# Two-layer graph kernel: degrees summed as rows and carried to columns by small transfers, zero tests in halves, direct sums kept in DRAM

## The chip, the cores and the metric
The kernel runs on one core of a Trainium2 chip (trn2). The metric is the device time of one execution in microseconds (us); lower is better.

## What is computed
```python
# adj: 8192 x 8192 f32, sparse (0.2%) plus its diagonal; x: 8192 x 64
h = relu(layernorm(x))
deg = sum(adj, axis=1)                            # per node
x = x + concat([h, adj @ h / (deg + 1)]) @ W.T    # layer 0
h = relu(layernorm(x)); support = h @ weight      # layer 1
mask = adj != 0;  rank = cumsum(mask, axis=1);  deg = rank[:, -1:]
k = min(deg, 100);  pos = rank - (deg - k)
w = mask * where(pos > 0, 0.5 ** (k - pos), 0)
x = x + w @ support + bias
```
So each node takes its last 100 neighbours in order, each weighted by half of the next one's weight.

## The kernel before
The host hands adj over transposed and reversed in order. The kernel goes through it once, in 8 strips of 1024 nodes. A strip has 16 groups of 4 tiles of 128 neighbours x 1024 nodes, so a group is one load of 2 MB into one of four slots of `adj` (`load`, ScalarE's DMA queue). For group `n` (strip `s`, group `g`, tile `k`):

- VectorE makes the mask of tiles 1 to 3 (`masks`, L992) two groups ahead, and adds the group to `deg_acc` (`row_sums`, L1006) one group ahead; each strip starts the sum with a copy (L1003). ScalarE makes the mask of tile 0 (`find_zeros`, L704), two groups ahead.
- TensorE counts: `totals` (L428) adds the masks of the groups into `tot_ps`, ScalarE copies that to `before` (`fetch_before`, L695), and SP moves it by two small transfers into row 0 of the masks (`put_before`, L299). `rank` (L443) then gives each edge its place, in two chunks of 512 columns, and ScalarE's `relu` turns that into a weight code. `l0` (L459) is the f32 product of adj with h.
- Most groups are *stored*: the codes (uint8) go to DRAM (`store`), and are used in a tail when all supports are known. There `relu` has two forms: *whole* over 1024 columns, where tiles alternate between the PSUM banks `rank_ps` and `part_ps` (`whole_relu`), or in two halves in `rank_ps` alone. Group 0 of every strip has halves, as `part_ps` may still hold sums.
- The last groups of a strip (DIRECT_GROUPS: 0, 2, 4, 4, 6, 8, 10, 12 of 16, 46 in all) are *direct*: their supports are known, so the codes (in halves, into `w_direct`) are multiplied at once and summed in `part_ps` (`direct`, L486).

The work at the end of a strip is spread over the next one by tables (`end_at`, `early_at`): an entry `(g, k)` hangs a piece behind tile `k` of group `g`. The pieces that the change touches:

- `fold` (VectorE, g = 14) folds `deg_acc` into `deg_part`, 128 x 1024. `end_degree` (TensorE, (15, 2), L532) brings the degrees into columns: for each of 8 tiles, 128 columns of `deg_part` are the weights and a column of ones moves. The first three groups are summed by TensorE instead (`sums`, L470, all rows of `e1_ps` the same); their sums, copied by ScalarE to `pe_sums`, come in by L535 in strip 0. `degree` (VectorE, g = 15, L1030 and L1032) makes 1 / (deg + 1).
- `end_agg` (TensorE, (0, 0), L544) waits for that and multiplies adj @ h by its half of W. `x1_scale`, `x1_mix`, `x1_add` (VectorE, g = 0, 1, 2) make the new x; mean, variance and h1 follow up to g = 7. At (8, 1) come the transposes `end_h1t` (L501), at (8, 3) `end_support`, then ScalarE and VectorE split the supports in two f16 parts. `first_supports` (POOL) moves 4 small pieces of them.
- `partial_copy` (ScalarE, (0, 1), L748) copies the direct sums of the last strip out of `part_ps`. `end_own` (TensorE, (9, 2)) merges them (L561) with the new x, transposed by products with the identity (L565), and `own_copy` keeps the sum in `x_all`.
- POOL's queue loads `adj_v` for each strip once `rank_v` is ready (L404) and then serves `first_supports`.

In the tail, 82 stored groups are read back (SP's queue, 9 slots), decoded by VectorE and ScalarE (L1093, L879), and multiplied with the supports (L655) into `rank_ps` and `part_ps` in turn. The pieces of the last strip hang behind stored groups by `end_late`. After three groups of the next strip, `sums_out` (ScalarE one half, VectorE the other), `merge_parts` (L633) and `result` finish a strip. In the opening, ScalarE waits for both biases before the first `fetch_before`:
```python
            act.wait_ge(biases_ready, 2)
            fetch_before(0)
```

## Time and profile before
| | |
|---|---|
| median of 3 runs (lowest, highest) | 1161.72 us (1159.3, 1162.5) |
| the profiled execution | 1161.46 us |
| its span, first to last instruction | 1159.7 us |
| TensorE / VectorE / ScalarE busy | 97% / 85% / 78% |
| mean granted TensorE clock | 0.998 |
| moved by DMA | 363.07 MB, mean 313 GB/s |

Durations below come from the profiled execution. In a timeline or chain a row tells start, duration, engine, line, operation, output<-input. PE is TensorE's products, PEld its weight loads, DVE VectorE, ACT ScalarE; a q behind a name means the engine's sequencer or queue. An f32 product shows as two records.

### The profile page before, as it was taken

To read this page: it belongs to the slowest core of one execution; us is meant where nothing else is said; L and a number is where in the kernel's file an instruction comes from. 1 tells how busy PE (TensorE), PEld (TensorE's weight loads), DVE (VectorE), ACT (ScalarE), POOL (GpSimd) and SP (SyncE) were. 2 spreads that over 40 slices of the span, in tenths; PEclk is the share of its full clock that TensorE was granted. 3 is DMA by queue.
4 is the path that set the end of the run, shared out by engine and by line. 5 is a ranking of instruction groups with operands and counts; after the bars stand their busy time and mean duration, and the time that the engine had idled before them with its cause. 6 is when DMAs were issued, how large, how long until landed. Compare 5 with 4: busy or idle time off the path is not lost.

```text
span 1159.7 us, 18135 instructions
## 1 busy us (share of the span) xinstructions
PE 1119.9 (97%) x7101; PEld 466.9 (40%) x7101; DVE 985.0 (85%) x576; ACT 905.5 (78%) x1154; POOL 60.2 (5%) x84
## 2 busy tenths in 40 slices
PE   6899999999999999999999999999999999999998
PEld 2333433443334333433344344434443444444443
DVE  6899899989987998799878977897779868788775
ACT  3788688878887888788777877787878877796773
POOL 4000000100010001000000000000000000020000
PEclk9999999999999999999999999999999999999999
DMA  9899999989996999799877977797669762888871
GB/s 365 296 391 398 371 346 421 367 330 358 411 363 250 357 410 359 261 346 407 311 274 292 406 276 264 258 409 272 238 259 364 272 232 80 298 286 297 303 257 71
DMA packets 47523, 363.07 MB, mean 313 GB/s; under 512 B 7216, under 2 KB 8336, under 8 KB 31056
## 3 DMA queue, kind: packets, MB, share of 16 engines
q10 hardware_dynamic: 30384, 308.82, 69.4%
q1 hardware_dynamic: 14576, 49.03, 11.8%
q0 software_dynamic: 2480, 4.07, 1.1%
q8 instruction: 57, 0.93, 0.3%
q14 instruction: 26, 0.21, 0.0%
HBM read 315.72 MB, written 45.09 MB: 311 GB/s over the span
## 4 chain that ended last, share of the span: by engine, by line
PE 66%; DVE 17%; ACT 6%; DMA 4%; issue 4%; ACTq 1%; SPq 0%; DVEq 0%
PE l L459 23%; PE rank L443 11%; DVE deg_acc L1006 8%; PE tot L428 7%; DVE mask L992 6%; PE rank L655 6%; PE part L655 5%; PE part L486 5%; DMA mask<-before 3%; PE part L443 3%; ACT code L733 2%; ACT w_direct L728 2%; PE e L507 1%; PE e L532 1%; PE e L501 1%
## 5 line engine op out<-in xcount | busy, mean ns | idle before, releaser
L459 PE MATMUL l<-adj,h_all 128*64 128x512 f32 x2048 | 527.3, 595 | 11.5 <-DMA adj<-adj_t 10.2
L1006 DVE TENSOR_TENSOR deg_acc<-deg_acc,adj 128x4096 f32<-128x4096 f32 x117 | 517.0, 4419 | 0.0
L992 DVE TENSOR_SCALAR mask<-adj 128x3072 bf16<-128x3072 f32 x128 | 225.0, 1758 | 99.7 <-PE rank L443 85.4
L728 ACT ACTIVATE w_direct<-rank 128x512 int16<-128x512 f32 x276 | 160.3, 597 | 68.7 <-PE rank L443 64.7
L443 PE MATMUL rank<-mask,here 128*64 128x512 bf16 x944 | 182.4, 386 | 9.4 <-ACT w_direct L728 5.4
L733 ACT ACTIVATE code<-part 128x1024 uint8<-128x1024 f32 x148 | 151.2, 1021 | 37.5 <-PE part L443 36.9
L459 PEld LDWEIGHTS l<-adj,h_all 128*64 128x64 f32 x2048 | 145.1, 137 | 81.9 <-issue 20.6
L704 ACT ACTIVATE mask<-adj 128x1024 bf16<-128x1024 f32 x128 | 134.5, 1051 | 2.3 <-DMA adj<-adj_t 2.3
L733 ACT ACTIVATE code<-rank,rank_bias 128x1024 uint8<-128x1024 f32 (+1 forms) x90 | 93.2, 1038 | 40.4 <-PE rank L443 37.3
L443 PEld LDWEIGHTS rank<-mask,here 128*64 128x64 bf16 x944 | 52.8, 109 | 159.8 <-ACT code L733 58.6
L443 PE MATMUL part<-mask,here 128*64 128x512 bf16 x592 | 115.4, 385 | 0.6 <-ACT code L733 0.4
L733 ACT ACTIVATE code<-rank 128x1024 uint8<-128x1024 f32 (+1 forms) x122 | 103.8, 860 | 10.3 <-PE rank L443 10.0
L486 PE MATMUL part<-w_direct,support 128*64 128x512 bf16 x736 | 110.1, 379 | 0.0
L443 PE MATMUL rank<-mask,here_z 128*64 128x512 bf16 x512 | 98.7, 382 | 6.2 <-DMA mask<-before 4.0
L428 PE MATMUL tot<-mask,later 128*64 128x512 bf16 x768 | 104.2, 379 | 0.0
L695 ACT ACTIVATE before<-tot,before_bias 128x512 bf16<-128x512 f32 x128 | 88.9, 694 | 19.1 <-PE tot L428 15.5
L728 ACT ACTIVATE w_direct<-rank,rank_bias 128x512 int16<-128x512 f32 x92 | 61.8, 689 | 14.4 <-PE rank L443 11.8
L443 PEld LDWEIGHTS part<-mask,here 128*64 128x64 bf16 x592 | 33.8, 109 | 89.0 <-ACT code L733 50.0
L486 PEld LDWEIGHTS part<-w_direct,support 128*64 128x64 f16 x736 | 41.6, 110 | 63.9 <-issue 25.9
L879 ACT ACTIVATE adj<-adj 128x1536 int16<-128x1536 uint8 (+1 forms) x43 | 64.7, 1572 | 0.0
L1093 DVE TENSOR_SCALAR adj<-adj 128x2560 int16<-128x2560 uint8 (+1 forms) x43 | 63.3, 1520 | 0.0
L443 PEld LDWEIGHTS rank<-mask,here_z 128*64 128x64 bf16 x512 | 29.4, 110 | 81.9 <-issue 43.2
(159 smaller groups left out, 869.7 us busy)
## 6 DMA issues: line engine op xcount, KB each, us to landing
adj<-adj_t ACTq DMA_DIRECT2D x126, 2048.0 KB, 9.8
codes<-code ACTq DMA_DIRECT2D x82, 512.0 KB, 11.2
adj<-codes SPq DMA_DIRECT2D x45, 512.0 KB, 5.2
mask<-codes SPq DMA_DIRECT2D x18, 512.0 KB, 5.1
code<-codes SPq DMA_DIRECT2D x10, 512.0 KB, 5.0
deg_acc<-codes SPq DMA_DIRECT2D x9, 512.0 KB, 4.9
adj<-adj_t SPq DMA_DIRECT2D x2, 2048.0 KB, 11.4
mask<-before SPq DMA_DIRECT2D x256, 4.0 KB
```

Of the source, the lines that this page charges most:

```text
L428: ins = nc.tensor.matmul(tot_ps[halves[c], :], matrix[:, tiles - 1 - tau:2 * tiles - 1 - tau], mask[:, n % RING, k, chunks[c]], start=tau ...
L443: ins = nc.tensor.matmul(bank[rows, chunks[c]], matrix[:, rows], mask[:, n % RING, k, chunks[c]], start=True, stop=True, skip_group_check= ...
L459: ins = nc.tensor.matmul(l0_ps[halves[c], :], h_all[:, place(tau), :], adj[:, n % SLOTS, cols], start=tau == 0, stop=True, skip_group_chec ...
L486: ins = nc.tensor.matmul(part_ps[rows, chunks[c]], support[:, place(tau), rows], w_direct[:, t % 2, chunks[c]], start=opening, stop=True, ...
L655: ins = nc.tensor.matmul(o_ps[s % 2][c], support[:, place(g * GROUP + k), :], w[:, k * STRIP + c * CHUNK:k * STRIP + (c + 1) * CHUNK], sta ...
L695: nc.scalar.activation(before[:, n % RING, :], tot_ps[:], ACT.Identity, bias=before_bias[:, 0:1]).then_inc(before_ready, 1)
L704: nc.scalar.activation(mask[:, n % RING, OWN_TILE, :], adj[:, n % SLOTS, OWN_TILE * STRIP:(OWN_TILE + 1) * STRIP], ACT.Abs_reciprocal_sqrt ...
L728: nc.scalar.activation(w_direct[:, k % 2, cols].bitcast(I16), rank_ps[:, cols], ACT.Relu, bias=bias, scale=CODE_UNIT).then_inc(relu_done, 1)
L733: nc.scalar.activation(code[:, stored_index(n) % RING, k, cols], bank[:, cols], ACT.Relu, bias=bias).then_inc(relu_done, 1)
L879: nc.scalar.activation(code_rooms[slot][1][:, cols], code_rooms[slot][0][:, cols], ACT.Copy, scale=CODE_UNIT).then_inc(dec_act, 1)
L992: nc.vector.tensor_scalar(mask[:, n % RING, OWN_TILE + 1:, :].rearrange("p k i -> p (k i)"), adj[:, n % SLOTS, (OWN_TILE + 1) * STRIP:], 0 ...
L1006: nc.vector.tensor_tensor(deg_acc[:], deg_acc[:], adj[:, n % SLOTS, :], ALU.add).then_inc(deg_added, 1)
```

## The change
Degrees are summed as rows: ones are the weights and `deg_part` moves, onto the TensorE sums of strip 0. ScalarE copies the rows, POOL carries them into columns of `st` by 8 transfers of 128 elements a strip. Group 0 has whole relus from tile 2 on; the copy of the direct sums goes in halves between the relus; the zero test goes in halves where relus do. The direct sums of strips 1 to 6 are stored in DRAM and read back in the tail, where VectorE adds them to the sums. The linear part and x are added early (g = 14). `degree` moves to g = 1, in the tail behind decode 3. The first `fetch_before` waits for one bias.
```diff
-    def whole_relu(n):
-        return n % groups > 0 and not is_direct(n)
+    def whole_relu(n, k):
+        return (n % groups > 0 or k >= 2) and not is_direct(n)
...
+    def bank_of(n, k):
+        return k % 2 if whole_relu(n, k) else 0
...
+            def degree_columns(e):                                # POOL
+                pool.wait_ge(deg_copied, e + 1)
+                for t in range(TILES):
+                    half, part = divmod(t, TILES // 2)
+                    row = feat_t[F * half:F * half + 1, part * P:(part + 1) * P]
+                    pool.dma_start(st[:, 9, place(t):place(t) + 1], row.rearrange("o (p x) -> o p x", x=1)).then_inc(deg_in, 16)
...
                 pool.dma_start(adj_v[:], rows_t[s]).then_inc(adj_v_in, 16)
                 if s:
+                    degree_columns(s - 1)
+                if s > 1:
+                    pool.wait_ge(part_ready, s - 1)
+                    pool.dma_start(partials[s - 1], partial_t[:]).then_inc(partial_out, 16)
+                if s:
                     first_supports(s - 1)
+            degree_columns(strips - 1)
...
+            for s in range(1, strips - 1):
+                pool.dma_start(partial_rooms[s], partials[s]).then_inc(partial_in, 16)
             first_supports(strips - 1)
...
-                if whole_relu(n) and k == 1 and n // groups > 1:      # rank, TensorE
+                if n % groups == 0 and k == 3 and c == 0 and n // groups > 1:
                     pe.wait_ge(part_ready, n // groups - 1)
...
-                else:                                              # end_degree
-                    pe.wait_ge(pe_sums_ready, 1)
-                for t in range(TILES):
-                    col = deg_ps[:, place(t):place(t) + 1]
-                    ins = nc.tensor.matmul(col, deg_part[:, t * P:(t + 1) * P], ones[:, 0:1],
-                                           start=True, stop=True, skip_group_check=True)
-                    if e == 0:
-                        ins = nc.tensor.matmul(col, pe_sums[:, in_half(t)], half_ones[:, t // 4:t // 4 + 1],
-                                               start=False, stop=True, skip_group_check=True)
+                for c in range(2):
+                    ins = nc.tensor.matmul(e1_ps[halves[c], :], ones[:], deg_part[:, chunks[c]], start=e > 0, stop=True,
+                                           skip_group_check=True)
...
-                pe.wait_ge(r_ready, e + 1)                         # end_agg
+                pe.wait_ge(deg_copied, e + 1)
...
-                if e:                                              # end_own
-                    pe.wait_ge(part_ready, e)
-                    for c in range(2):
-                        nc.tensor.matmul(e0_ps[halves[c], :], merge[:], partial_t[:, chunks[c]],
-                                         start=True, stop=True, skip_group_check=True)
-                for t in range(0, TILES, 2):
-                    both = t_a[:, t:t + 2, :].rearrange("p t f -> p (t f)")
-                    ins = nc.tensor.matmul(e0_ps[:, in_pair(t)], both, ident[:], start=e == 0, stop=True,
-                                           skip_group_check=True)
-                ins.then_inc(own_ps, 1)
+                transposes(t_a).then_inc(own_ps, 1)
...
                 for c in range(2):                                 # merge_parts
+                    pe.wait_ge(o_dve, 2 * s + c + 1)
+                    ins = nc.tensor.matmul(e1_ps[halves[c], :], merge[:], feat_o[c], start=True, stop=True)
...
+            def find_half(n, c):                                   # ScalarE
+                tile_free(n)
+                ins = zeros_in(n, c * CHUNK, (c + 1) * CHUNK)
+                if c == 1:
+                    ins.then_inc(zeros_ready, 1)
...
+                act.wait_ge(deg_in, 128 * (e + 1))                 # h1t_copy
...
+            def degree_copy(e):                                    # at (15, 2)
+                act.wait_ge(deg_done, e + 1)
+                nc.scalar.activation(feat_t[:], e1_ps[:], ACT.Copy).then_inc(deg_copied, 1)
...
-            act.wait_ge(biases_ready, 2)                           # opening
+            act.wait_ge(biases_ready, 1)
             fetch_before(0)
...
             piece_std(2)
+            act.wait_ge(biases_ready, 2)
...
                     relu(n, k, 0)
+                    if k == 0 and n + 2 < total and n and not whole_relu(n, 0):
+                        find_half(n + 2, 0)
+                    if g == 0 and k == 1 and s > 1:
+                        partial_copy(s - 1, 0)
                     relu(n, k, 1)
+                    if g == 0 and k == 1 and s > 1:
+                        partial_copy(s - 1, 1)
                     if k == 0 and n + 2 < total and n:
-                        find_zeros(n + 2)
+                        if whole_relu(n, 0):
+                            find_zeros(n + 2)
+                        else:
+                            find_half(n + 2, 1)
...
             def degree(e):                                         # VectorE
-                dve.wait_ge(deg_done, e + 1)
+                dve.wait_ge(deg_in, 128 * (e + 1))
...
+            def lin_x(e):
+                dve.wait_ge(lin_done, e + 1)
+                if e:
+                    dve.wait_ge(lo_done, e)
+                step(nc.vector.tensor_tensor(t_b[:], e0_ps[:].rearrange("p (t f) -> p t f", f=F), x_all[:, own(e), :], ALU.add))
...
-            end_at = {0: [x1_scale], 1: [x1_mix], 2: [x1_add], 3: [x1_mean], 4: [x1_centre], 5: [x1_squares], 6: [x1_var], 7: [h1_part],
+            end_at = {1: [degree, x1_scale], 2: [x1_add], 3: [x1_mean], 4: [x1_centre], 5: [x1_squares], 6: [x1_var], 7: [h1_part],
...
-                if g == groups - 1:
-                    degree(s)
...
                 if g == groups - 2:
+                    lin_x(s)
                     fold(s)
...
-            end_late = {1: [x1_scale, x1_mix, x1_add, x1_mean, x1_centre, x1_squares, x1_var], 5: [h1_part], 9: [residue]}
+            end_late = {3: [degree, x1_scale, x1_add, x1_mean, x1_centre, x1_squares, x1_var], 5: [h1_part], 9: [residue]}
...
+                for c in range(2):                                 # sums_out, VectorE alone
+                    sums = rank_ps[:, chunks[c]] if s % 2 == 0 else part_ps[:, chunks[c]]
+                    if s:
+                        ins = nc.vector.tensor_tensor(feat_o[c], sums, partial_rooms[s][:, chunks[c]], ALU.add)
+                    else:
+                        ins = nc.vector.tensor_copy(feat_o[c], sums)
+                    ins.then_inc(o_dve, 1)
```

## Rows read from the trace of the kernel before

**Rows 1.** The page, busy time of each engine.
```profile
PE 1119.9 (97%) x7101; PEld 466.9 (40%) x7101; DVE 985.0 (85%) x576; ACT 905.5 (78%) x1154; POOL 60.2 (5%) x84
```

**Rows 2.** Chain of waits, 596 to 625 us; start us, us, what.
```profile
608.26 1.88 PE e L532 x16
...
615.13 0.86 PE l L459 x4
...
616.84 0.72 ACT partial_t L748
```

**Rows 3.** Timeline of this boundary; brackets: idle before, releaser.
```profile
606.12 2.03 POOL L404 DMA_DIRECT2D adj_v<-rows_t  x1 [38.79 <-DVE rank_v L1025]
...
610.18 0.17 DVE L1030 TENSOR_SCALAR st<-e 128x8 f32<-128x8 f32 x1 [2.15 <-PE e L532]
...
610.58 0.60 ACT L728 ACTIVATE w_direct<-rank 128x512 int16<-128x512 f32 x1 [2.02 <-PE rank L443]
...
611.66 1.76 DVE L992 TENSOR_SCALAR mask<-adj 128x3072 bf16<-128x3072 f32 x1 [1.08 <-PE rank L443]
...
613.34 4.42 DVE L1006 TENSOR_TENSOR deg_acc<-deg_acc,adj 128x4096 f32<-128x4096 f32 x1
...
619.89 1.76 DVE L992 TENSOR_SCALAR mask<-adj 128x3072 bf16<-128x3072 f32 x1 [1.53 <-PE rank L443]
```

**Rows 4.** Busy time, strip 2; last: granted clock, DMA share, GB/s.
```profile
264.00:313.00 49.00, 48.02 (x308) 17.86 (x306) 48.31 (x27) 43.03 (x50) 0.00 (x0) 1.00 0.95 380
```

**Rows 5.** One line, L501 (transposes), what ended its idle time.
```profile
  DVE t_c L1076: 7.6, 9
```

**Rows 6.** Timeline, end of strip 0.
```profile
137.53 0.38 PE L532 MATMUL e<-ones,deg_part 128*128 128x1 f32 x2
...
141.86 1.92 PE L459 MATMUL l<-adj,h_all 128*64 128x512 f32 x4
```

**Rows 7.** Busy time by stretch, end of strip 0; granted clock after POOL.
```profile
142.00:144.00 2.00, 2.00 (x9) 0.47 (x7) 0.00 (x0) 0.00 (x0) 0.00 (x0) 0.50 0.45 181
```

**Rows 8.** POOL issues and landing times of support_v, then out_t.
```profile
L358 POOL DMA_DIRECT2D support_v<-support x32: 504/511/2054, 217.2 to 1018.0; - x32
...
DMA to landing us min/median/max: 3.3/5.1/7.3
...
L410 POOL DMA_DIRECT2D out_t<-t_a x4: 542/1224/1224, 1032.9 to 1152.5; - x4
```

**Rows 9.** Timeline of a direct group, strip 5.
```profile
719.24 0.69 ACT L728 ACTIVATE w_direct<-rank,rank_bias 128x512 int16<-128x512 f32 x1 [0.33 <-PE rank L443]
...
719.83 1.05 ACT L704 ACTIVATE mask<-adj 128x1024 bf16<-128x1024 f32 x1
...
720.75 0.60 PE L486 MATMUL part<-w_direct,support 128*64 128x512 bf16 x4
720.78 1.75 ACT L728 ACTIVATE w_direct<-rank 128x512 int16<-128x512 f32 x3
...
721.42 0.41 PE L443 MATMUL rank<-mask,here 128*64 128x512 bf16 x2
```

**Rows 10.** Chain of waits, 684 to 701 us, direct groups.
```profile
684.17 1.77 DVE mask L992
...
692.17 1.77 DVE mask L992
```

**Rows 11.** Chain of waits, 625 to 740 us, pieces of strip 5.
```profile
667.70 0.59 PE e L501 x4
...
681.55 1.09 PE e L565 x8
```

**Rows 12.** Timeline of the opening.
```profile
29.30 0.62 PE L443 MATMUL rank<-mask,here_z 128*64 128x512 bf16 x4 [1.00 <-DMA mask<-before]
```

**Rows 13.** Timeline, VectorE at the start of the tail.
```profile
990.86 0.69 DVE L1041 TENSOR_TENSOR t_a<-e,st 128x512 f32<-128x512 f32 x1 [1.72 <-PE e L544]
...
996.21 4.49 DVE L1093 TENSOR_SCALAR adj<-adj 128x4096 int16<-128x4096 uint8 x2
```

More of the change, by code:

```diff
@@ L277, in build_program @@
         assert len(code_rooms) == CODE_SLOTS
+        h_flat = h_all[:].rearrange("p t f -> p (t f)")
+        partial_rooms = [None] + [h_flat[:, q * STRIP:(q + 1) * STRIP] for q in range(4)]
+        partial_rooms.append(adj_flat[:, 15 * words:16 * words])
+        partial_rooms.append(w_direct[:].rearrange("p a c -> p (a c)").bitcast(F32))
+        partial_rooms.append(partial_t[:])
+        assert len(partial_rooms) == strips
         by_dve = [m not in ACT_DECODES for m in range(stored_total)]
@@ L380, in _ @@
             nc.gpsimd.nop().then_inc(consts, 1)
-            for matrix in (w1, w2, wn, ident, half_ones, support_v):
+            for matrix in (w1, w2, wn, ident, support_v):
                 link(nc.gpsimd.memset(matrix[:], 0.0))
             diagonal(ident[:], 1.0, 0)
-            for half in range(2):
-                link(nc.gpsimd.memset(half_ones[halves[half], half:half + 1], 1.0))
             link(nc.gpsimd.memset(merge[:], 0.0))
@@ L437, in rank @@
                     pe.wait_ge(relu_done, relus(*last_in_bank(n, k, c)))
-                if whole_relu(n) and k == 1 and n // groups > 1:
+                if n % groups == 0 and k == 3 and c == 0 and n // groups > 1:
                     pe.wait_ge(part_ready, n // groups - 1)
-                bank = part_ps if whole_relu(n) and k % 2 else rank_ps
+                bank = part_ps if bank_of(n, k) else rank_ps
                 matrix = here_z if k == OWN_TILE else here
@@ L696, in fetch_before, with zeros_in, tile_free @@
                                      ).then_inc(before_ready, 1)
-            def find_zeros(n):
+            def zeros_in(n, first, last):
+                own_tile = adj[:, n % SLOTS, OWN_TILE * STRIP + first:OWN_TILE * STRIP + last]
+                return nc.scalar.activation(mask[:, n % RING, OWN_TILE, first:last], own_tile, ACT.Abs_reciprocal_sqrt,
+                                            scale=ZERO_SCALE, bias=ZERO_BIAS)
+            def tile_free(n):
                 act.wait_ge(adj_in[n % SLOTS], 16 * (n // SLOTS + 1))
@@ L731, in relu @@
                     bias = rank_bias[:, 0:1] if k == OWN_TILE else 0.0
-                    bank = part_ps if whole and k % 2 else rank_ps
+                    bank = part_ps if bank_of(n, k) else rank_ps
                     nc.scalar.activation(code[:, stored_index(n) % RING, k, cols], bank[:, cols], ACT.Relu, bias=bias
@@ L883, in _ @@
                         part(e_last)
-                if s and m - code_start[s] == 2:
-                    sums_out(s - 1)
-            sums_out(strips - 1)
         @block.vector
```

81 lines of the change are left out of this document (39 added, 42 removed).

## The prediction

> **What bounds the kernel now.** The page first: TensorE is busy nearly the whole span, VectorE and ScalarE have some air [rows 1]. The profiled execution took 1161.46 us with a span of 1159.7; the median of the runs is 1161.72, so a sum against the one stands for the other. A difference of 0.3% (3.5 us) is about what a measurement can tell.
>
> The chain of waits through the boundary of strips 4 and 5 comes next [rows 2]: nearly every piece is TensorE's, and a piece of ScalarE, such as the copy of the direct sums, stands there only where a rank product waits for it. What is taken off TensorE there comes off the span, unless VectorE takes over. The timeline says whether it can [rows 3]: around the boundary VectorE itself waits for TensorE (2.15 us for the degree products, then 1.08 and 1.53 us before its masks). Later in a strip it is different: from 264 to 313 us VectorE is busy 48.31 of 49 us and the DMA engines 95% [rows 4], and the transposes of the new h (L501) wait for VectorE, 7.6 us in all in 9 places [rows 5]. So a strip has three parts: boundary and direct groups belong to TensorE, groups 1 to 8 of strips 1 to 5 end with VectorE, and the tail alternates.
>
> **Part by part.**
>
> *Degrees as rows.* Eight pairs of weight loads and one-column products take 1.88 us of the chain [rows 2]. They become two f32 products of 512 columns into the two column halves; four such records (one tile of l0) take 0.86 us [rows 2]. With the start of the block that is 0.95 us less, in strips 1 to 6: 5.7 us. In strip 0 the block also holds the products of the TensorE sums: it starts at 137.53, and l0 follows at 141.86, so it takes about 4 us, and that l0 takes 1.92 us, twice as long as usual [rows 6]; the granted clock from 142 to 144 us is 0.50, the 1.2 GHz level, after these one-column products [rows 7]. The new block takes about 0.95 us at the 2.4 GHz level, which frees 3.0 + 1.7 us. But the added VectorE piece (x plus linear part, one operation as long as x1_scale's 0.69 us, before the fold) delays the masks there, whose next reader has no slack: 0.7 us back. Net 4.0.
>
> *What the rows cost elsewhere.* ScalarE copies 128x512 (0.60 us) right behind the products; ScalarE idles 2.02 us there now [rows 3], and behind the copy wait only the relus of tile 3, which TensorE reads after 1.3 us of other work. The aggregate products then wait for this copy, no longer for VectorE. POOL issues eight transfers of 128 elements of 4 bytes. Ahead in its queue stands the load of adj_v (2.03 us [rows 3]), done by then; behind it the partial store, the support rows (needed 80 us later) and, in the last strip, six reloads. A POOL issue takes 0.51 us in the median, but 2.03 beside VectorE's copy [rows 3, 8]. Copy done at 609.9 (in times of strip 5), eight issues and one VectorE mask of 1.76 us: the last is issued by 615.5. The support rows land 5.1 us after issue in the median, 7.3 at worst [rows 8]: 620.4, at worst 622.8. VectorE asks for them in group 1 after mask and addition (1.76 + 4.42 [rows 3]): the mask now starts at 619.89 and will start 1.6 us earlier, so it asks at 624.4. Hidden, with 2 to 4 us to spare. Their cost is then nil on the path; the new wait has x1_scale and the following masks behind it.
>
> *VectorE's order.* In groups 1 to 8 it has the degree's two small operations (0.17 us the first [rows 3]; 0.45 for both with their waits, an estimate) and the scaling that was in group 0, but no longer x1_mix (equal). Strips 1 to 5 have no slack by group 8: +0.45 x 5 = +2.2 us. Behind group 9, where TensorE gets faster, VectorE will lag by some tenths: +0.5.
>
> *Group 0 of a strip.* Tiles 2 and 3 become whole relus in alternating banks, and the copy of the direct sums is interleaved in halves. Now ScalarE's copy stands on the chain with 0.72 us [rows 2], and the relus and the `before` fetch queued behind it follow there. Laid out anew, product by product (a tile of l0 0.86, a rank pair 0.22, totals 0.86, with ScalarE's relus of 0.60 and 1.02 and half copies of 0.6 beside them), group 0 ends 0.6 us earlier: 6 x 0.6, and 0.4 in strip 1: 4.0. The third tile's bank needs the copy finished; it is by 617.5, the product asks at 618.2.
>
> *Zeros in halves.* In a direct group the whole zero test (1.05 us [rows 9]) stands between the relus of tile 0 and tile 1; the relu starts at 720.78, the product that needs its bank at 721.42, although TensorE was free at 720.75 + 0.43 [rows 9]: 0.24 us per group. Half a test fits into ScalarE's 0.33 us hole before the second relu; a half costs 0.60 (the 512-column relu without bias) to 0.69 (with it) [rows 3, 9]. The relu then starts about 0.3 us earlier and the stall goes. Check by sum: 4 x 0.86 (l0) + 8 x 0.22 (rank) + 0.86 (totals) + 4 x 0.43 (direct) = 7.8 against the 8.00 from mask to mask [rows 2, 10]. 44 of the 46 direct groups test zeros: 44 x 0.23 = 10.1 us, at least nil (if halves cost what they free).
>
> *Own rows.* The two merges go (two pairs of f32 records of 512 columns, 0.86 like a tile of l0 [rows 2]), and four transposes (0.59) replace eight records of products with the identity (1.09) [rows 11]: 1.36 us in strips 2 to 7, 0.5 in strip 1: 8.7.
>
> *Direct sums via DRAM.* Six stores of 512 KB beside the adj loads of groups 0 and 1, and as many reloads beside the code loads; nobody waits for them, but small transfers beside them land later: +1.0, from nil to 3.
>
> *Opening.* `before` is no longer held by the rank bias. The first rank product now waits 1.00 us for it [rows 12]: -1.0, at worst nil, as VectorE's pieces of h are near the path there.
>
> *Tail.* The last degree and own blocks save 0.95 + 1.4. But VectorE's chain to h1 now stands behind decode 3 and waits for the columns. It starts at 990.86 and ends at 996.2, with decodes 3 and 5 (2.2 us each) behind it [rows 13]. New: copy at 988.5, eight issues with a decode beside them until 993.3, landing (3.3 us, the least of [rows 8], as little else loads) 996.6, then 0.45 + 4.75 us: 1001.8. Decode 5 (2.2 us) ends at 1004.1 where TensorE wants it near 1000.5. Decode 6 follows behind h1's last operations at about 1007. Net of both savings, the ninth stored group starts 2.0 us later than now: +2.0. By a landing at best (2 us) this would be +0.8, at worst (7.3) +6. By the Trainium skill (DMA: Bandwidth & Descriptors, Anatomy of one DMA) a POOL transfer has a fixed cost of some 2.0 us, by which the tail loses about 1.3 us less; every landing in this trace is longer than that, so the sum stays by the rows. At the very end two additions of 0.69 us run one after the other, where two engines copied side by side, and the merges start as before: +0.7.
>
> Sum: 5.7 + 4.0 + 4.0 + 10.1 + 8.7 + 1.0 = 33.5 saved; 2.2 + 0.5 + 1.0 + 2.0 + 0.7 = 6.4 lost. 1161.46 - 27.1 = 1134.4, say 1134.
>
> **Rivals.**
> A. *Halves save nothing*: each ScalarE operation carries its own start, two halves 1.2 to 1.4 us against 1.05, and the stall stays. Against it: ScalarE's hole of 0.33. 1134 + 10 = 1144.
> B. *VectorE takes the boundary gains back*: its lag in groups 1 to 8 is not reset by the wait of 1.53 us, or DMA at 95% holds the loads. Then the degree, group-0 and own savings of strips 1 to 5 are lost (5 x 1.55 + 4.6 = 12): 1146. For it speaks the stretch of [rows 4]; against it stand the waits of [rows 3].
> C. *The columns come late: slower.* One mechanism: 128 separate elements cost POOL what adj_v's 128 rows do (2.03 us instead of 0.51), or queue behind adj packets. Issues then end at 626.2, landing at 630.7, and VectorE asks at 624.4: 6.3 us late. In strips 1 to 5 that reaches TensorE in full (31), in 6 and 7 in part (7), in the tail about 10: 1134 + 48 = 1182. It turns the sign from about 4 us of lateness. Against it: out_t's 128 rows were issued in 0.54 us at the least [rows 8], and adj_v's long issue lay beside the copy. The Trainium skill (DMA: Bandwidth & Descriptors, Specifications) wants at least 512 bytes for line rate and says that smaller ones are read, modified and written, which speaks for C; no row here has such elements going out of one partition into 128.
> D. *The change doesn't do what it says*: the half tests or whole relus bring no different order in the queues. This is within A.
>
> **Chances.** Forecast 0.62, A 0.13, B 0.15, C 0.10, half of it past its turning point. Faster: 0.62 + 0.13 + 0.15 + 0.04 = 0.94; slower 0.04; within 0.3%: 0.02. The forecast's own bounds (direct 6 to 11, tail 0.8 to 6, contention 0 to 3, the DVE terms) give 1128 to 1142; the range reaches to A and B and leaves out C: 1127 to 1149.
>
> **What would show it.** Degree block near 1.0 us with granted clock 1.0 behind strip 0; direct groups 7.75 to 7.8 us from mask to mask; group 0 of a strip about 7.5 instead of 8.1; no wait of the degree operation in strips 1 to 7, but one of some 5 us in the tail; POOL issues of 0.51 us. Wrong if VectorE idles on the columns inside a strip (C), if the rank products still wait for `w_direct` in every direct group (A), or if L501's wait grows by more than 0.5 us per strip (B).

## The result and the profile after

The changed kernel takes 1149.06 us (median of 4 runs, 1148.1 to 1150.15) against 1162.11 (4 runs, 1159.3 to 1163.4) for the kernel before in the same comparison: ratio 0.9894 [0.9871, 0.9917], 12 to 13 us faster. Measured again beside other kernels it took 1147.37 against 1161.8, ratio 0.9875 [0.9857, 0.9893]. The forecast was 1134, so less than half of the expected 27 us arrived, and 1149.06 lies just outside the range. The profiled execution took 1149.93 us, its span is 1148.2 (before 1159.7).

The page of the profile: TensorE is busy 23.6 us less than in [rows 1], and the span shrank by 11.5 only. POOL's busy time, nearly twice that of before, is its issues.
```profile
PE 1096.3 (95%) x6929; PEld 445.9 (39%) x6929; DVE 988.3 (86%) x584; ACT 908.9 (79%) x1195; POOL 110.8 (10%) x157
```

**Where the time went.** The timeline's first rank product of each strip, and the first product of the tail, cut the span into marks (us):

| | before | after | forecast | measured |
|---|---|---|---|---|
| strip 1 starts | 143.99 | 139.78 | -5.0 | -4.2 |
| strips 1 to 7 | 847.3 | 827.8 | -25.75 | -19.4 |
| tail to end of span | 168.5 | 180.6 | +3.65 | +12.1 |

The forecast's column sorts the terms of its sum by these marks. So strips 1 to 7 fall short by 6.3, the tail by 8.5 and the start by 0.8. The start is the least certain row: in another profile of the same changed kernel (e9) strip 1 starts at 136.18, and in e1, whose strip 0 is that of the kernel before, at 142.09.

The chain of waits of the changed kernel at the boundary of strips 4 and 5. Columns as in [rows 2].
```profile
596.88 0.86 PE e L557 x4
...
597.95 0.86 PE l L487 x4
...
606.05 0.86 PE l L487 x4
...
614.99 1.12 ACT code L759
```
The degree block is 0.86 us instead of 1.88, the ScalarE copy of the direct sums has left the chain. The timeline of the same boundary, VectorE and the new pieces; columns as in [rows 3]:
```profile
597.79 0.60 ACT L800 ACTIVATE feat_t<-e 128x512 f32<-128x512 f32 x1 [0.61 <-PE e L557]
...
598.68 5.51 POOL L374 DMA_DIRECT2D st<-feat_t  x8 [1.19 <-ACT feat_t L800]
...
607.24 1.76 DVE L1023 TENSOR_SCALAR mask<-adj 128x3072 bf16<-128x3072 f32 x1 [2.00 <-PE part L471]
...
613.25 0.17 DVE L1061 TENSOR_SCALAR st<-st 128x8 f32<-128x8 f32 x1
...
614.35 1.75 DVE L1023 TENSOR_SCALAR mask<-adj 128x3072 bf16<-128x3072 f32 x1
```
The degree operation (L1061) starts without any idle time before it: the columns are there. The air is in the wrong place. VectorE idles 2.00 us before the mask at 607.24, which waits for TensorE's last rank product of group 0 (tile 3), and is then busy without a break.

The timeline of the changed kernel at the start of the tail, which strip 7's columns reach late:
```profile
965.21 0.60 ACT L800 ACTIVATE feat_t<-e 128x512 f32<-128x512 f32 x1 [0.60 <-PE e L557]
...
966.10 6.25 POOL L374 DMA_DIRECT2D st<-feat_t  x8 [38.91 <-ACT feat_t L800]
966.23 2.29 DVE L1125 TENSOR_SCALAR adj<-adj 128x4096 int16<-128x4096 uint8 x1 [1.81 <-DMA adj<-codes]
...
976.59 0.17 DVE L1061 TENSOR_SCALAR st<-st 128x8 f32<-128x8 f32 x1 [8.06 <-DMA st<-feat_t]
...
981.72 2.29 DVE L1125 TENSOR_SCALAR adj<-adj 128x4096 int16<-128x4096 uint8 x1
...
984.06 5.20 PE L666 MATMUL rank<-adj,support 128*128 128x512 bf16 x16 [5.79 <-DVE adj L1125]
```
Eight issues take 6.25 us, the columns are in 10.7 us after the copy, VectorE idles 8.06 us, and its next decode (981.72) keeps TensorE idle for 5.79 us. The stretches of this window: engines' busy time, then granted clock, DMA share, GB/s.
```profile
967.00:978.00 11.00, 9.35 (x45) 3.81 (x44) 2.78 (x5) 8.62 (x5) 8.49 (x14) 1.00 1.02 374
978.00:984.00 6.00, 0.28 (x2) 0.00 (x0) 5.79 (x9) 2.16 (x3) 0.00 (x0) 0.70 1.03 417
984.00:990.00 6.00, 5.94 (x23) 2.67 (x24) 5.90 (x9) 1.06 (x2) 0.00 (x0) 0.73 0.87 317
```
TensorE resumes with a granted clock of 0.73, between the levels of 1.2 and 2.4 GHz, so part of the stretch ran at 1.2: the wait costs more than its own length. The 16 products of 984.06 take 5.20 us; from 972.87, at a clock of 1.00, 24 such products took 5.41, so 16 would take 3.6, an estimate, and the lower clock cost some 1.6 us.

**The end of the span.** What POOL does there is something the prediction did not look at. The instructions of the program's last line, kernel before (duration in ns, three times the same as there is one, then its start in us):
```profile
L120 POOLq DRAIN  x1: 4551/4551/4551, 1154.9 to 1154.9; - x1
...
L120 SPq DRAIN  x1: 7/7/7, 1158.6 to 1158.6; - x1
```
and of the changed kernel:
```profile
L123 POOLq DRAIN  x1: 10104/10104/10104, 1137.8 to 1137.8; - x1
...
L123 SPq DRAIN  x1: 7/7/7, 1142.0 to 1142.0; - x1
```
The output has landed when SP's DRAIN starts: 1158.6 before, 1142.0 after. POOL's own DRAIN ends at 1159.5 and at 1147.9, so it holds the span by 0.9 us before and by 5.9 after.

### The profile page after: what moved, and what is told of

Same layout as the page of the kernel before. It is cut to its first block, busy times and chain, and to the rows that moved or that the text cites. A ratio compares the mean times of both kernels' runs of the same rounds, so it can differ in the third digit from the quotient of the medians.

```text
span 1148.2 us, 17886 instructions
## 1 busy us (share of the span) xinstructions
PE 1096.3 (95%) x6929; PEld 445.9 (39%) x6929; DVE 988.3 (86%) x584; ACT 908.9 (79%) x1195; POOL 110.8 (10%) x157
## 3 DMA queue, kind: packets, MB, share of 16 engines
q1 hardware_dynamic: 14576, 49.03, 11.8%
## 4 chain that ended last, share of the span: by engine, by line
PE 66%; DVE 18%; ACT 5%; DMA 5%; issue 3%; ACTq 1%; POOL 0%; SPq 0%; DVEq 0%; POOLq 0%
PE l L487 24%; PE rank L471 11%; DVE deg_acc L1037 8%; PE tot L456 7%; PE part L514 6%; PE rank L666 5%; PE part L666 5%; DVE mask L1023 5%; DMA mask<-before 3%; PE part L471 3%; ACT code L759 2%; PE e L535 2%; ACT w_direct L754 1%; PE e L529 1%; ACT mask L711 1%
## 5 line engine op out<-in xcount | busy, mean ns | idle before, releaser
L759 ACT ACTIVATE code<-part 128x1024 uint8<-128x1024 f32 x156 | 159.4, 1022 | 33.7 <-PE part L471 32.8
L471 PE MATMUL rank<-mask,here 128*64 128x512 bf16 x912 | 176.1, 386 | 9.1 <-ACT w_direct L754 4.7
L711 ACT ACTIVATE mask<-adj 128x512 bf16<-128x512 f32 (+1 forms) x179 | 145.3, 812 | 2.0 <-DMA adj<-adj_t 2.0
L471 PE MATMUL part<-mask,here 128*64 128x512 bf16 x624 | 120.7, 384 | 0.6 <-ACT code L759 0.4
L759 ACT ACTIVATE code<-rank 128x1024 uint8<-128x1024 f32 (+1 forms) x98 | 93.7, 956 | 10.8 <-PE rank L471 10.7
L913 ACT ACTIVATE adj<-adj 128x1536 int16<-128x1536 uint8 (+1 forms) x43 | 65.9, 1574 | 12.1 <-DMA adj<-codes 8.2
L366 POOL DMA_DIRECT2D support_v<-support x32 | 24.1, 760 | 508.5 <-ACT support L812 508.5
## 6 DMA issues: line engine op xcount, KB each, us to landing
adj<-adj_t ACTq DMA_DIRECT2D x126, 2048.0 KB, 10.1
codes<-code ACTq DMA_DIRECT2D x82, 512.0 KB, 11.5
```

The source lines that it names most:

```text
L471: ins = nc.tensor.matmul(bank[rows, chunks[c]], matrix[:, rows], mask[:, n % RING, k, chunks[c]], start=True, stop=True, skip_group_check= ...
L711: return nc.scalar.activation(mask[:, n % RING, OWN_TILE, first:last], own_tile, ACT.Abs_reciprocal_sqrt, scale=ZERO_SCALE, bias=ZERO_BIAS)
L759: nc.scalar.activation(code[:, stored_index(n) % RING, k, cols], bank[:, cols], ACT.Relu, bias=bias).then_inc(relu_done, 1)
L913: nc.scalar.activation(code_rooms[slot][1][:, cols], code_rooms[slot][0][:, cols], ACT.Copy, scale=CODE_UNIT).then_inc(dec_act, 1)
```

## The experiments

The theory after the first look was that three things ate the gain: POOL's eight transfers per strip (late in the tail, and a longer DRAIN), VectorE's order in groups 0 to 8, and zero tests that were no stall in half of the groups. Rivals were contention by the DRAM traffic, the reloads in POOL's queue, and a cost of the transfers inside the strips. Strip and tail figures below are from the profiled executions, by the marks of the table above.

**e1: the transfers alone, on the kernel before.** Eight transfers of 128 elements a strip into a scratch tile, at the place where the change has its own; extra work that nobody reads.
```diff
+            def extra(e):
+                pool.wait_ge(deg_done, e + 1)
+                for t in range(TILES):
+                    row = ident[0:1, 0:P]
+                    pool.dma_start(scratch[0:P, e * TILES + t:e * TILES + t + 1], row.rearrange("o (p x) -> o p x", x=1)
+                                   ).then_inc(extra_in, 16)
...
                 if s:
+                    extra(s - 1)
                     first_supports(s - 1)
+            extra(strips - 1)
             first_supports(strips - 1)
```


> The kernel before, with 64 more POOL transfers of 128 elements (8 a strip, behind the degree products; a constant row into a scratch tile that nobody waits for until the end). Theory D: POOL's last instruction, a DRAIN, grows with the number of transfers POOL has issued: 55 transfers before took 4.551 us, 131 in the changed kernel 10.104, so 0.53 + 0.0731 each. Here 119: 9.2 us, and the span grows by about 4.7 us through the end alone; within the strips nothing moves. Rival by bytes (4.07 MB and 10.40 MB): the drain stays at 4.6 us and the time within 1 us. Rival by packets (2480 and 6256; here 4528): 7.6 us. If the transfers cost something inside a strip (port, DMA engines), the start of the tail moves by more than 1 us.

Measured: 1165.11 against 1160.0, ratio 1.004 [1.0024, 1.0056]. Nothing moved inside the strips (the tail starts at 989.83, before 991.25), and the whole loss is in POOL's DRAIN:
```profile
L120 POOLq DRAIN  x1: 9777/9777/9777, 1153.5 to 1153.5; - x1
```
64 transfers more made it 5.2 us longer. The expected 9.2 us came from a line through 55 and 131 transfers and was 0.6 short; growing with bytes or with packets would have given 4.6 or 7.6. A line through the kernel before (55, 4.55 us) and e11 below (39, 3.24 us) has 0.0817 us per transfer and gives 9.8 for 119. So eight small transfers a strip do cost 5 us, but at the end of the program: that is a term by itself, not the late columns of rival C.

**e2: two transfers instead of eight, on POOL.** ScalarE's copy permutes the row, so that a transfer carries four elements to each partition; VectorE's degree operation reads them back in order (that line and the semaphore counts are not shown).
```diff
-                for t in range(TILES):
-                    half, part = divmod(t, TILES // 2)
-                    row = feat_t[F * half:F * half + 1, part * P:(part + 1) * P]
-                    pool.dma_start(st[:, 9, place(t):place(t) + 1], row.rearrange("o (p x) -> o p x", x=1)).then_inc(deg_in, 16)
+                for half in range(2):
+                    row = feat_t[F * half:F * half + 1, :]
+                    pool.dma_start(st[:, 9, half * 4:half * 4 + 4], row.rearrange("o (p t) -> o p t", t=4)).then_inc(deg_in, 16)
...
-                nc.scalar.activation(feat_t[:], e1_ps[:], ACT.Copy).then_inc(deg_copied, 1)
+                nc.scalar.activation(feat_t[:].rearrange("q (p t) -> q t p", t=4), e1_ps[:].rearrange("q (t p) -> q t p", t=4), ACT.Copy
+                                     ).then_inc(deg_copied, 1)
```


> The changed kernel, with the columns carried by 2 POOL transfers a strip of 16 bytes per partition instead of 8 of 4 bytes. By D: 83 transfers, drain 6.6 us, 3.5 us off the end. By packets (4720): 7.8 us; by bytes: 10.1, as it was. In the tail VectorE now waits 8.06 us for the columns; 6 issues of 0.78 us less bring them about 4.7 us earlier, so the wait falls to 3 to 4 us, TensorE's gap of 6.16 us in front of stored group 5 to about 1.5. Together about 8 us faster than the changed kernel: 1141. If the columns' landing is set by the DMA engines (share 1.02 there) and not by the issues, the wait stays above 6 us and the time near 1145.

Measured: 1141.99, ratio 0.984 [0.9809, 0.9872]. 83 POOL transfers, DRAIN 6.84 us. From the start of the tail, its sixth stored group (5, from 0) starts at 13.29 (10.77 before, 16.47 with the change) and group 9 at 23.43 (21.68 and 27.30). VectorE's wait for the columns falls from 8.06 to 5.86 us, not to the expected 3 to 4: the two transfers still land 5.9 and 5.7 us after their issue. So fewer transfers are a part of the cure in the tail, not all of it.

**e3: the two transfers on SP's queue.** As e2, but the issuing engine is SP: behind `put_before` in group 15, in the tail behind the seventh read.
```diff
                     put_before(n + 2)
+                if g == groups - 1 and s < strips - 1:
+                    degree_columns(s)
...
                 elif 7 <= m < CODE_SLOTS:
+                    if m == 7:
+                        degree_columns(strips - 1)
```


> The same 2 transfers a strip, issued by SP's queue (in the tail ahead of code load 7). By D: 67 POOL transfers, drain 5.4 us, 4.7 us off the end. Columns land 2 to 3 us after ScalarE's copy: VectorE's wait in the tail under 2 us, no gap in front of group 5 beyond 1 us. Strips unchanged, as the degree was not waited for there. 10 to 11 us faster than the changed kernel: 1138 to 1139. Rival: what delays the tail is the saturated DMA; then only the drain's 4.7 us come: 1144.

Measured: 1135.7, ratio 0.9783 [0.9757, 0.9809]: 13 us below the change, with the degrees still as rows. The timeline of e3 at the start of the tail:
```profile
962.21 1.09 ACT L800 ACTIVATE feat_t<-e 128x512 f32<-128x512 f32 x1 [0.60 <-PE e L557]
...
963.33 1.18 SPq L315 DMA_DIRECT2D st<-feat_t  x2
...
967.14 0.18 DVE L1062 TENSOR_SCALAR st<-st 128x8 f32<-128x8 f32 x1 [1.98 <-DMA st<-feat_t]
...
972.28 2.29 DVE L1127 TENSOR_SCALAR adj<-adj 128x4096 int16<-128x4096 uint8 x1
```
VectorE waits 1.98 us instead of 8.06. Groups 5 and 9 start 10.51 and 19.77 us into the tail, both earlier than before the change, and the last support product ends at 161.0 (162.0 before, 168.5 with the change). From the start of the tail to the end of the span it is 168.4 us against the change's 180.6: 4.6 of these 12.2 are the DRAIN, the rest the columns. The strips are not quite unchanged: 2 to 7 are 0.2 to 0.5 us longer each than in the change, 1.7 in all, and in e2 likewise, so it is not the queue. Both have ScalarE's longer copy (1.09 us against 0.60); that this is the cause was not tried. POOL's DRAIN, with 67 transfers:
```profile
L123 POOLq DRAIN  x1: 5531/5531/5531, 1127.7 to 1127.7; - x1
```
Issue and landing of the columns, changed kernel, then e3 (issue in ns, minimum, median, maximum; then landing in us):
```profile
L374 POOL DMA_DIRECT2D st<-feat_t x64: 537/537/2543, 139.8 to 971.8; - x64
...
DMA to landing us min/median/max: 2.0/6.1/7.5
```
```profile
L315 SPq DMA_DIRECT2D st<-feat_t x16: 537/578/1306, 135.0 to 963.9; - x16
...
DMA to landing us min/median/max: 2.0/2.1/12.6
```
The median landing on SP is a third of POOL's with eight transfers; e2's two on POOL landed in 3.9 us in the median, so number and queue both count. SP's maximum of 12.6 us, at the boundary of strips 0 and 1, was hidden here and matters in e4. By the Trainium skill (DMA: Bandwidth & Descriptors, Anatomy of one DMA) a transfer of POOL's has a fixed cost of about 2.0 us; POOL's minimum agrees, its median does not, and SP's median comes near the same figure. POOL's longest issue, 2.54 us against 0.54, stood beside VectorE's decode of 966.23. The Trainium skill (SBUF — State Buffer, two separate sides) tells of such a pair: while VectorE runs an operation in a mode that takes both of its ports, POOL can't write the descriptors of its transfers, and transfers from the queues of ScalarE and SP are free of that. That the decode ran in such a mode is not shown here; POOL's long issue beside it agrees, and SP's longest issue is 1.31.

**e4: VectorE's degree chain in group 0.** On e3. It should use the idle 2.00 us before the mask of group 0, and be out of the way in groups 1 and 2.
```diff
-            end_at = {1: [degree, x1_scale], 2: [x1_add], 3: [x1_mean], 4: [x1_centre], 5: [x1_squares], 6: [x1_var], 7: [h1_part],
+            end_at = {0: [degree, x1_scale, x1_add], 3: [x1_mean], 4: [x1_centre], 5: [x1_squares], 6: [x1_var], 7: [h1_part],
```


> As e3, and degree, x1_scale and x1_add go back into group 0, where VectorE idles 2.0 us before the mask of group 1. Theory V: in strips 1 to 5 groups 1 to 8 are paced by VectorE, whose work there grew: the mask of group 2 starts 1.2 us after TensorE's group, 0.34 before the change. Taking the two degree operations (0.45), x1_scale and x1_add (0.7 each) out shortens groups 1 to 8 by 0.85 to 1.5 us a strip: 4 to 7 us below e3, 1132 to 1134. Rival: the loads (DMA share 0.95 there) pace these groups: under 1 us below e3.

Measured: 1135.07 (1129.94 to 1138.46), ratio 0.9773 [0.9731, 0.9815]. Not told apart from e3 by its median, and its strips say why. Strips 2 to 5 are 0.8, 1.4, 1.3 and 0.5 us shorter than in e3, strip 1 is 5.1 us longer. VectorE's timeline of e4 there:
```profile
138.19 4.42 DVE L1038 TENSOR_TENSOR deg_acc<-deg_acc,adj 128x4096 f32<-128x4096 f32 x1
148.71 0.17 DVE L1062 TENSOR_SCALAR st<-st 128x8 f32<-128x8 f32 x1 [6.10 <-DMA st<-feat_t]
```
One landing took 11.8 us, at a DMA share of 0.97 from 137 to 149 us, and everything behind the degree waited: that is rival C's lateness, at the boundary of strips 0 and 1, once VectorE asks a group earlier. The four runs lie in two pairs (1138.46 and 1138.16, 1131.97 and 1129.94), and the profile is of the first; that the late landing is missing in the second pair is likely, not shown.

**e5: group 0 in halves again.**
```diff
-        return (n % groups > 0 or k >= 2) and not is_direct(n)
+        return n % groups > 0 and not is_direct(n)
...
-                if n % groups == 0 and k == 3 and c == 0 and n // groups > 1:
+                if n % groups == 1 and k == 1 and c == 0 and n // groups > 1:
```


> The changed kernel with group 0 of a strip in halves again (all relus there in one bank). Theory V: in strips 1 to 5 the mask of group 1 is what counts, and the new order brought it only 0.13 us forward (8.07 us behind the start of group 0 before, 7.94 now) while TensorE gained 0.47. So undoing it costs 0.5 us in strips 6 and 7 and 0.1 in the others: 1 to 1.5 us slower than the changed kernel's 1149.1, and group 0 back at 8.1 us. Rival, the forecast's own count: 0.47 to 0.6 in six strips and 0.4 in one, 3 to 4 us slower.

Measured: 1148.57 against 1160.25, ratio 0.9895 [0.9872, 0.9919]. The lengths of strips 2 to 5 are those of the change to 0.1 us, 6 and 7 are 0.1 and 0.5 longer. Of the last, 0.2 is strip 7's last group, which is longer in e6, e7 and e8 as well, so it is not the relus'. Group 0 comes back to 7.9 us only, not to the expected 8.1: the whole relus are half of its gain (8.1 before, 7.7 with the change). In strips 2 to 5 the groups 1 to 8 give the 0.2 us back (53.2 instead of 53.4). So whole relus are worth some 0.3 us in strips 6 and 7 and at most 0.5 in strips 1 to 7. The copy in halves stays in e5, so the other half of group 0's gain was not tried by itself.

**e6: whole zero tests again.**
```diff
                     relu(n, k, 0)
-                    if k == 0 and n + 2 < total and n and not whole_relu(n, 0):
-                        find_half(n + 2, 0)
...
                     if k == 0 and n + 2 < total and n:
-                        if whole_relu(n, 0):
-                            find_zeros(n + 2)
-                        else:
-                            find_half(n + 2, 1)
+                        find_zeros(n + 2)
```


> The changed kernel with the zero test whole again. Theory: only direct groups in which TensorE had a hole gained, those without an end piece (8.0 to 7.8 us), 22 of them: 22 x 0.24 = 5.3 us slower, with the groups at 8.5 and 9.0 us unmoved. Rival, the forecast's count of 44: 10 us slower.

Measured: 1151.37, ratio 0.9921 [0.9895, 0.9948]. Strips 1 to 7 take 832.8 us instead of 827.8; without the 0.2 us of strip 7's last group (see e5) the halves are worth 4.8 us. The loss without them grows with the number of direct groups (0.2, 0.2, 0.4, 0.8, 1.4, 1.8 in strips 2 to 7). A wait of TensorE for ScalarE with whole tests, e6's timeline in group 4 of strip 7:
```profile
872.49 1.06 ACT L711 ACTIVATE mask<-adj 128x1024 bf16<-128x1024 f32 x1
...
873.67 1.76 ACT L754 ACTIVATE w_direct<-rank 128x512 int16<-128x512 f32 x3
...
874.32 0.41 PE L471 MATMUL rank<-mask,here 128*64 128x512 bf16 x2 [0.33 <-ACT w_direct L754]
```

**e7: no direct sums in DRAM, own rows merged with products as before.**
```diff
-                if s > 1:
-                    pool.wait_ge(part_ready, s - 1)
-                    pool.dma_start(partials[s - 1], partial_t[:]).then_inc(partial_out, 16)
...
-            for s in range(1, strips - 1):
-                pool.dma_start(partial_rooms[s], partials[s]).then_inc(partial_in, 16)
...
-                transposes(t_a).then_inc(own_ps, 1)
+                if e:
+                    pe.wait_ge(part_ready, e)
+                    for c in range(2):
+                        nc.tensor.matmul(e0_ps[halves[c], :], merge[:], partial_t[:, chunks[c]],
+                                         start=True, stop=True, skip_group_check=True)
...
-                    if s:
-                        ins = nc.vector.tensor_tensor(feat_o[c], sums, partial_rooms[s][:, chunks[c]], ALU.add)
-                    else:
-                        ins = nc.vector.tensor_copy(feat_o[c], sums)
+                    ins = nc.vector.tensor_copy(feat_o[c], sums)
```


> The changed kernel without the way through DRAM: merges and identity products in the own block again, the sums kept in x_all. Group 9 of strips 2 to 7 back from 6.9 to 8.3 (8.9 to 10.3 where direct), 0.5 in strip 1: 8.7 us slower. Back come POOL's 12 transfers at the end (0.3 to 1.0 us) and, if the reloads (DMA share 1.02 at 967 to 978 us) delay the tail, 1 to 3 us of its start. So 5 to 8 us slower than 1149.1; below 4 if the reloads are what opens the gap before stored group 5.

Measured: 1156.81, ratio 0.9972 [0.9958, 0.9986]. Strips 1 to 7 take 8.9 us more, or 8.7 without strip 7's last group (see e5), which answers the 8.7 of the forecast. VectorE's wait for the columns at the start of the tail stays (7.7 us), so stores and reloads are not its cause.

**e8: reloads behind the last support rows in POOL's queue.**
```diff
+            first_supports(strips - 1)
             for s in range(1, strips - 1):
                 pool.dma_start(partial_rooms[s], partials[s]).then_inc(partial_in, 16)
-            first_supports(strips - 1)
```


> The changed kernel with the six reloads behind the last support rows in POOL's queue, 25 us later. If the columns are late through POOL's issues (6.25 us for eight), the 8.06 us wait and the gap before group 5 stay, and the time is within 1 us of 1149.1. If the reloads' share of the DMA engines delays them or the codes, the wait shrinks by 2 us or more.

Measured: 1147.13, ratio 0.9881 [0.9857, 0.9906], the same as the change, and VectorE's wait is 8.5 us. The reloads are ruled out a second time.

**e9: the change itself, once more.** No edit; it stands beside e10 and e11.

> The changed kernel itself once more, on the chip of e10 and e11, as the measure for them: 1146 to 1150 us. In strip 0 the groups that wait for `before` differ from run to run (7.4 or 6.2 us each); strips 1 to 7 should take 827.8 us again within 0.5, and the tail 180.6.

Measured: 1147.37 (1146.42 to 1147.68), ratio 0.9875 [0.9857, 0.9893]. Strips 2 to 7 repeat to 0.1 us, the tail to 0.4. Strip 0 doesn't: it ends at 136.2 instead of 139.8. What varies there is the length of its groups: several take 7.0 to 7.4 us in one profile and 6.2 in the other.

**e10: e4, but the chain of strip 0 stays in group 1 of strip 1.**
```diff
-                for part in end_at.get(g, []) if s else []:
+                for part in end_at.get(g, []) if s > 1 or s and g else []:
                     part(s - 1)
+                if n == groups + 1:
+                    degree(0)
+                    x1_scale(0)
+                    x1_add(0)
```


> As e4, but strip 1 keeps the degree, scaling and addition in group 1, since there the columns landed 6.1 us after VectorE wanted them. Theory V: strips 2 to 5 gain 0.7 to 1.3 us each against e3 and strip 1 loses nothing: 4 to 5 us below e3's 1135.7, so 1131. Rival: the gain of e4's strips was a luck of its profiled run, and the time is within 1 us of e3.

Measured: 1134.77 (1131.11 to 1136.07), ratio 0.9766 [0.9743, 0.9789]. The 6 us wait is gone, and VectorE's idle time before the mask of group 0 is 0.36 us instead of 2.20. Strips 2 to 5 are 1.0, 1.4, 1.3 and 1.0 us shorter than e3's (4.7 in all), but the median is only 0.9 below e3's, and the ratios, as the two were measured in different comparisons, are 2 us apart with intervals that overlap. The profiles put strips 0 and 1 at 1.0 and 1.4 us longer than e3's; strip 0 varies, as said at e9, and strip 1 is 112.2 us long in e11, 113.5 here. How much of the 4.7 holds in the median stays open.

**e11: support rows on SP too.** As e10, and `first_supports` of strips 0 to 6 is issued by SP in group 10.
```diff
+                if s and g == 10:
+                    first_supports(s - 1)
...
-                if s:
-                    first_supports(s - 1)
```


> As e10, with 28 of the 32 support transfers on SP's queue as well: POOL issues 39 transfers instead of 67. The drain: at 0.0817 us each and 0.06 besides 3.2 us (5.5 at 67). The end is then set by SP, which is done about 4.3 us after the last DRAIN of POOL begins, so of the 2.3 us about 1.3 come off the span: 1129.7. If the drain had a floor of its own near 4.5 us, it would show 4.5 and the time stay at e10's less 0.9.

Measured: 1133.55 (1130.94 to 1134.97), ratio 0.9755 [0.9734, 0.9776], the lowest median of all, 13.8 below the change in the same comparison; from e10 (1134.77) it is not told apart. The end of its span:
```profile
L123 POOLq DRAIN  x1: 3244/3244/3244, 1124.8 to 1124.8; - x1
...
L123 SPq DRAIN  x1: 7/7/7, 1129.0 to 1129.0; - x1
```
POOL is done at 1128.1, ahead of SP: the DRAIN no longer ends the span.

## Why the prediction was wrong, step by step

The direction was right, the size was not: 33.5 us saved less 6.4 lost, against 11.5 between the spans. The step that failed most is the tail, and its largest part was not in the sum at all. Two more failed: the zero tests were priced for 44 groups where 16 gained, and group 0's saving was added in full where VectorE did not pass it on.

*Degrees as rows: the mechanism right, the size 0.2 us a strip too small.* Group 15 of strip 2 went from 10.0 to 8.8 us, of strip 7 from 8.4 to 7.3: 1.14 each for the forecast's 0.95, 8.0 us in strips 1 to 7 instead of 6.65. Group 15 of strip 0 went from 12.9 to 9.0 (3.94 for the forecast's 4.0; its parts, with 0.7 for a late mask, were not seen one by one). The granted clock, 0.50 in [rows 7], is 1.00 in both stretches here:
```profile
138.00:140.00 2.00, 2.00 (x16) 0.76 (x13) 1.69 (x1) 1.14 (x3) 2.00 (x2) 1.00 0.97 391
140.00:142.00 2.00, 2.00 (x15) 1.09 (x12) 1.94 (x2) 2.00 (x4) 2.00 (x2) 1.00 0.95 380
```

*Own rows: right.* Group 9 went from 8.3 to 6.9 us in strip 2 (1.36, as forecast) and from 10.6 to 8.9 in strip 7, where 0.34 is the halves' (e6 has 9.2); e7 gives 8.7.

*Zeros in halves: half the size (10.1 forecast, 4.8 measured).* The price was right for the kind of group that [rows 9] shows; the number was not. The step "44 of the 46 direct groups test zeros: 44 x 0.23" took one group for all. Group by group, e6 against the change, sixteen groups gain: group 14 of strips 2 to 6, group 11 of strips 4 to 7 and groups 5 and 6 of strip 7 by 0.25 us each (8.00 to 7.75), group 9 of strips 5 to 7 and group 7 of strips 6 and 7 by 0.34 each, 4.5 us together. Groups 8, 10, 12, 13 and 15 gain nothing (in strip 7, 8.5 and 9.0 us in groups 12 and 13 with and without), nor does the first direct group of most strips, which loses up to 0.2. In groups 8, 12, 13 and 15 TensorE also has an end piece, and ScalarE may catch up meanwhile, so that no stall is left to take away. That is argued only, and it is not the whole reason: group 9 has such a piece and gained most, group 10 has none on TensorE (ScalarE splits supports there) and gained nothing.

*Group 0 and VectorE's order: +1.8 forecast, -1.8 measured.* VectorE's order was costed rightly (+0.45 a strip). The kernel before, behind the mask of 619.89 in [rows 3]:
```profile
626.50 1.75 DVE L992 TENSOR_SCALAR mask<-adj 128x3072 bf16<-128x3072 f32 x1
```
From mask to mask that is 6.61 us, and 7.11 (607.24 to 614.35 above) with the change: +0.50. What failed is the step "group 0 ends 0.6 us earlier: 6 x 0.6", as a saving of the whole kernel. TensorE's group 0 is shorter by 0.47 (8.1 to 7.7), 3.0 in all, but VectorE's mask waits for the last rank product of group 0, and that comes only 0.13 us earlier; the rest of the 0.47 lies behind it. VectorE then works without a break through groups 1 to 8, which end with it, as the prediction says itself. So groups 0 to 8 of strips 2 to 5 are not shorter but 0.35 us longer: groups 1 to 8 of strips 1 to 5 take 0.8 us more each, 4.1 in all. In strips 6 and 7 another 0.75 goes the same way (groups 1 to 8, e6 against the kernel before). That is rival B's mechanism for group 0, where it was given 0.15, though its "wait of 1.53 us" even grew to 2.00; the degree and own savings were kept. That the place of VectorE's chain matters is shown by e4 and e10: with the chain in group 0, strips 3 and 4 are shorter by 1.3 to 1.4 us each, 2 and 5 by 0.5 to 1.0. The sign named for B, L501's wait growing by more than 0.5 us per strip, did not show: it went from 7.6 to 7.9 in all. It was a poor sign.

*Lag of VectorE and DRAM contention (0.5 and 1.0): not seen.* With 5.3 and 3.6 missed above, 1.3 more from the degrees and 1.5 given back here, strips 1 to 7 should fall short by 6.1; they do by 6.3.

*Opening (-1.0):* the first rank product starts 1.1 us earlier (28.2 instead of 29.3), but strip 0's length varies by more than that, so whether it reaches the end is open.

*Tail: +3.65 forecast between the marks, +12.1 measured.* Three parts. First the columns. The step was "eight issues with a decode beside them until 993.3, landing 3.3": issue took 6.25 us where 4.8 were forecast, and landing 4.2 after the last. The mechanism was named, its consequence was too small: decode 5 comes later, TensorE is idle 5.79 us and comes back at a lower clock. By group 9 that made 5.6 us in place of 2.95: 2.7 short, and another 0.9 by the last support product. e3 takes all of it away, with the degrees still as rows. Second, the very end was costed at 0.7 for the additions: from VectorE's first piece of `sums_out` to the end of `result` the changed kernel needs 3.1 us against 2.6, so 0.5. The chain of waits of the changed kernel there:
```profile
1136.59 0.70 DVE neigh_t L1201
...
1137.34 1.68 PE e L645 x4
...
1139.04 0.69 DVE t_c L1212
```
Third, what no step had: POOL's DRAIN grew from 4.55 to 10.10 us, of which 5.0 lie behind SP's. [Rows 8] gave the issue and landing of POOL's transfers, and I costed those only; the last line of the program is in the trace of before, and 55 transfers stood beside its 4.55 us, but one kernel could not show that the one depends on the other. e1 shows it.

*Rival C* did not happen inside the strips of the change: the degree operation never waits there, and POOL's issues take 0.54 us in the median. It did in e4, through one late landing, and the tail had it in a milder form. *Rival A*'s outcome came true in more than half of the direct groups, but not by its mechanism: where the stall was, the halves removed it.

Two figures of the prediction do not follow from their rows: the columns' landing in the median is 620.6 (615.5 + 5.1), not 620.4, and rival C's 630.7 takes a landing of 4.5 us where [rows 8] have 5.1. Neither moves the forecast.

## What to carry to other kernels

Count transfers on POOL as work at the end of the kernel, not only where they are issued: a few wide ones on a queue with air in it gave 12 to 13 us here for the same data. A stall read in one group has to be looked for in every kind of group before it is multiplied; here it was there in 16 of 44. A saving on one engine counts only as far as it brings forward the instruction that the next engine waits for: of 0.47 us, 0.13 did. When a piece of VectorE is moved, ask which idle time it leaves and which it enters: 2 us of air in front of a mask is worth nothing to work that is placed behind it.

## What the runs showed of the hardware

POOL's DRAIN at the end against the number of POOL's transfers in the kernel:

| kernel | e11 | before | e3 | e2 | e1 | change |
|---|---|---|---|---|---|---|
| transfers on POOL | 39 | 55 | 67 | 83 | 119 | 131 |
| DRAIN, us | 3.24 | 4.55 | 5.53 | 6.84 | 9.78 | 10.10 |

The first five lie on a line of 0.0817 us per transfer. It repeats to 0.01 us: e7, with 119 transfers of another mix than e1, has 9.78 as well, e4 and e10 have e3's 5.53, e9 the change's 10.10. The change lies 0.65 us below the line; why is open. The twelve transfers of the direct sums add 0.98 from the kernel before to e3 and only 0.33 from e7 to the change, so it is not their kind.

SP's landing of the same two transfers was 2.1 to 2.5 us in the median and 11.8 to 12.6 at most, in e3, e4 and e10, each time the second transfer at the boundary of strips 0 and 1; in e4 the DMA share there was 0.97. In e11 the maximum was 5.4, at the same place. What makes such a landing late was not tried by itself.

ScalarE's permuting copy of 128x512 took 1.09 us, the plain one 0.60. A transfer of 128 elements to 128 partitions showed in the packets as 16 of 32 bytes at 0.015 us each in the median, issued in 0.54 us, not in the 2.03 of `adj_v`. The Trainium skill (DMA: Bandwidth & Descriptors, Specifications) has read-modify-write below 512 bytes; e1 shows no cost of it inside the strips.
